# Row maxima of an attention group in two halves of two heads, and weight loads behind a later row-max transfer

### What does this kernel compute?

```python
q_for_k = q_lat @ wqk_w.T + wqk_b
att = jnp.einsum('bhql,bhkl->bhqk', q_for_k, k_lat) * L ** (-0.5)
att = jnp.where(causal[None, None], att, -jnp.inf)
att = jax.nn.softmax(att, axis=-1)
y_lat = jnp.einsum('bhqk,bhkl->bhql', att, v_lat)
...
h = jax.nn.silu(g) * u
yo = jnp.einsum('tei,ehi->teh', h, down_w)
```

### What does the change do?

Each group's sixteen row maxima are reduced, transposed, cast and sent in two halves of two heads, each half with its own `rowmaxT` buffer and its own semaphores. The list of maximum tiles goes by halves and has 12 tiles in place of 11; the ten score tiles are reordered in the same way. The first half's transpose stands two maximum tiles behind the half's last one, the second half's where the single one stood. Scores stand one piece earlier behind the maxima (`MAX_LEAD` 2 for 3), and the first values piece behind score tile 8 in place of 6. The weight loads move from the groups 13, 14 and 15 (numbered from 0) to 14 and 15; ScalarE's first load also waits until the second half's row of group 14 is in, and its tenth for that of group 15. Five weights are split in group 14 and eleven in group 15, in place of seven and nine.

```diff
+EARLY_LOADS = 9
...
-ST_TILES = ([[(h, 0, 0)] for h in range(GH)]
-            + [[(h, 1, 0), (h, 3, T - P)] for h in range(GH)]
-            + [[(h, 2, 0), (h + 1, 2, T - 2 * P)] for h in (0, 2)])
+ST_TILES = [tile for h in (0, 2) for tile in
+            ([(h, 0, 0)], [(h + 1, 0, 0)], [(h, 1, 0), (h, 3, T - P)], [(h + 1, 1, 0), (h + 1, 3, T - P)],
+             [(h, 2, 0), (h + 1, 2, T - 2 * P)])]
...
-MAX_TILES = ([(3, h, 1) for h in range(GH)] + [(2, h, 1) for h in range(GH)]
-             + [(1, 0, 2), (1, 2, 2)] + [(0, 0, 4)])
+MAX_TILES = [tile for h in (0, 2) for tile in
+             ((3, h, 1), (3, h + 1, 1), (2, h, 1), (2, h + 1, 1), (1, h, 2), (0, h, 2))]
 NMX = len(MAX_TILES)
+HALF_MX, HALF_ST = NMX // 2, ST_UNITS // 2
...
-MAX_LEAD = 3
+MAX_LEAD = 2
...
-            extras += [(0.00, ("values", g - 1, 1)), (0.00, ("maxT", g)),
+            extras += [(0.00, ("values", g - 1, 1)), (0.00, ("maxT", g, 1)),
                        (0.00, ("values", g - 1, 3)), (0.00, ("values", g - 1, 2)),
...
                 main.append(("max", g + 1, u))
+                if u == HALF_MX + 1:
+                    main.append(("maxT", g + 1, 0))
             if 0 <= u - MAX_LEAD + 1 < ST_UNITS:
                 main.append(("score", g, u - MAX_LEAD + 1))
-                if u - MAX_LEAD + 1 == 6:
+                if u - MAX_LEAD + 1 == HALF_ST + 3:
                     main.append(("values", g, 0))
...
-            extras += [(0.35 + 0.10 * k, ("stage", k)) for k in range(5)]
         if g == NG - 2:
             extras += [(0.02 + 0.15 * k, ("scatter", 0, 5 + k)) for k in range(3)]
-            extras += [(0.30 + 0.07 * k, ("stage", 5 + k)) for k in range(7)]
-            extras += [(0.05 + 0.13 * k, ("weights", k)) for k in range(7)]
+            extras += [(0.06 + 0.06 * k, ("stage", k)) for k in range(EARLY_LOADS)]
+            extras += [(0.35 + 0.13 * k, ("weights", k)) for k in range(5)]
         if g == NG - 1:
-            extras += [(0.05 + 0.10 * k, ("stage", 12 + k)) for k in range(4)]
-            extras += [(0.08 + 0.10 * k, ("weights", 7 + k)) for k in range(5)]
-            extras += [(0.72 + 0.08 * k, ("weights", 12 + k)) for k in range(4)]
+            extras += [(0.02 + 0.05 * k, ("stage", EARLY_LOADS + k)) for k in range(NE - EARLY_LOADS)]
+            extras += [(0.05 + 0.10 * k, ("weights", 5 + k)) for k in range(4)]
+            extras += [(0.45 + 0.08 * k, ("weights", 9 + k)) for k in range(7)]
...
-        def sp_maxT(sp, g):
-            sp.wait_ge(maxT_ready, g + 1)
-            sp.dma_start(qstack[g % NSTACK][96:97, :, :].rearrange("o h (i t) -> o (h i) t", t=P).bitcast(F32),
-                         rowmaxT[:].bitcast(F32)).then_inc(maxrow_in[g % NSTACK], 16)
+        def sp_maxT(sp, g, x):
+            sp.wait_ge(maxT_ready, 2 * g + x + 1)
+            row = qstack[g % NSTACK][96:97, 2 * x:2 * x + 2, :].rearrange("o h (i t) -> o (h i) t", t=P)
+            sp.dma_start(row.bitcast(F32), rowmaxT[x][:].bitcast(F32)).then_inc(maxrow_in[g % NSTACK][x], 16)
...
-        def pe_maxT(pe, g):
-            bank = bank_to_fill(pe, ("maxT", g))
-            pe.wait_ge(mx_red, NMX * (g + 1))
-            nc.tensor.transpose(bank[0:NT * GH, 0:P], rowmax[:], ident[:]).then_inc(filled, 1)
+        def pe_maxT(pe, g, x):
+            bank = bank_to_fill(pe, ("maxT", g, x))
+            pe.wait_ge(mx_red, NMX * g + HALF_MX * (x + 1))
+            nc.tensor.transpose(bank[0:NT * GH // 2, 0:P], rowmax[:, 2 * x:2 * x + 2, :], ident[:]).then_inc(filled, 1)
 
         def pe_score(pe, g, u):
 
-            if u == 0:
-                wait_maxrow(pe, g)
+            if u % HALF_ST == 0:
+                wait_maxrow(pe, g, u // HALF_ST)
...
         def act_stage(act, k):
             if k == 0:
                 wait_latents_done(act)
+                wait_maxrow(act, NG - 2, 1)
+            if k == EARLY_LOADS:
+                wait_maxrow(act, NG - 1, 1)
             wait_weights_room(act, k)
             nc.scalar.dma_start(weight_raw(k), io["experts"][k]).then_inc(w_in[k], 16)
```

More of the change, by code:

```diff
@@ L110, in attention_pieces @@
                *both("rope_sum", 3)]
-    pieces += spread_over([("max", 0, u) for u in range(NMX)] + [("maxT", 0)],
+    pieces += spread_over([("max", 0, u) for u in range(HALF_MX + 2)] + [("maxT", 0, 0)]
+                          + [("max", 0, u) for u in range(HALF_MX + 2, NMX)] + [("maxT", 0, 1)],
                           [(0.40, ("rope_parts", 3, 0)), (0.45, ("rope_parts", 3, 1)), (0.68, ("xnorm", "norm1", 1)),
@@ L295, in build_program @@
         qstack, kstack = ([stacks[x, p] for p in range(NSTACK)] for x in "qk")
-        rowmaxT = sb(att, "rowmaxT", [NT * GH, P], F32R)
+        rowmaxT = [sb(att, f"rowmaxT{x}", [NT * GH // 2, P], F32R) for x in range(2)]
         val = sb(att, "val", [P, NT, NH, L])
@@ L353, in build_program @@
         q_in = [sem(f"q_in{p}") for p in range(NSTACK)]
-        maxrow_in = [sem(f"maxrow_in{p}") for p in range(NSTACK)]
+        maxrow_in = [[sem(f"maxrow_in{p}_{x}") for x in range(2)] for p in range(NSTACK)]
         mx_mm, mx_red, maxT_ready = sem("mx_mm"), sem("mx_red"), sem("maxT_ready")
@@ L399, in wait_k_stack, with wait_maxrow @@
             eng.wait_ge(k_in[g % NSTACK], 16 * K_DMAS * (g // NSTACK + 1))
-        def wait_maxrow(eng, g):
-            eng.wait_ge(maxrow_in[g % NSTACK], 16 * (g // NSTACK + 1))
+        def wait_maxrow(eng, g, x):
+            eng.wait_ge(maxrow_in[g % NSTACK][x], 16 * (g // NSTACK + 1))
         def wait_read(eng, name):
@@ L415, in wait_read @@
             elif kind == "maxT":
-                eng.wait_ge(maxT_ready, n + 1)
+                eng.wait_ge(maxT_ready, 2 * n + name[2] + 1)
             elif kind == "renorm":
@@ L948, in dve_max @@
         def dve_max(dve, g, u):
-            if g >= 1 and u == 0:
-                dve.wait_ge(filled, fills[("maxT", g - 1)] + 1)
+            if g >= 1 and u % HALF_MX == 0:
+                dve.wait_ge(filled, fills[("maxT", g - 1, u // HALF_MX)] + 1)
             i, h0, heads = MAX_TILES[u]
@@ L957, in dve_max, with dve_maxT @@
                                     AX_X, ALU.max).then_inc(mx_red, 1)
-        def dve_maxT(dve, g):
-            bank = filled_bank(dve, ("maxT", g))
+        def dve_maxT(dve, g, x):
+            bank = filled_bank(dve, ("maxT", g, x))
             if g >= 1:
-                wait_maxrow(dve, g - 1)
-            nc.vector.tensor_copy(rowmaxT[:], bank[0:NT * GH, 0:P]).then_inc(maxT_ready, 1)
+                wait_maxrow(dve, g - 1, x)
+            nc.vector.tensor_copy(rowmaxT[x][:], bank[0:NT * GH // 2, 0:P]).then_inc(maxT_ready, 1)
         def dve_renorm(dve, g):
```

### What did one profiled run look like?

How to read it: one execution, slowest core, us unless ns; L and a number is a source line. 1 busy time by engine, 2 the same in 40 slices (tenths; PEclk the granted TensorE clock), 3 DMA queues, 4 the chain that set the end, 5 groups by cost and what they waited for, 6 DMA issues and landing times. The chain is left out here.

```text
span 635.9 us, 11650 instructions
## 1 busy us (share of the span) xinstructions
PE 541.1 (85%) x3814; PEld 428.6 (67%) x3814; DVE 420.0 (66%) x916; ACT 271.8 (43%) x529; POOL 258.9 (41%) x250
## 2 busy tenths in 40 slices
PE   4668999979999799999977888899993599999950
PEld 3456666656776576766655545888993599999940
DVE  6776665767779956788674758458841267864872
ACT  2121245434453444544432638376661256565310
POOL 6824341371323503323077624030377256601773
PEclk9787799989999999999977855899998699999995
DMA  7369769778595994988859644354682579854642
GB/s 243 97 83 116 99 132 175 143 144 142 81 181 111 161 148 70 183 134 121 147 123 259 205 143 141 125 166 167 183 261 104 180 215 287 254 186 147 186 131 76
DMA packets 71896, 99.36 MB, mean 156 GB/s; under 512 B 8320, under 2 KB 51872, under 8 KB 71840
## 3 DMA queue, kind: packets, MB, share of 16 engines
q1 hardware_dynamic: 62336, 72.66, 53.6%
q0 software_dynamic: 6912, 18.88, 9.7%
q10 hardware_dynamic: 2592, 7.08, 3.3%
HBM read 35.55 MB, written 37.75 MB: 115 GB/s over the span
## 5 line engine op out<-in xcount | busy, mean ns | idle before, releaser
L955 DVE TENSOR_REDUCE rowmax<-bank 128x1 f32<-128x512 f32 (+3 forms) x176 | 107.9, 635 | 58.0 <-PE bank L674 57.6
L809 ACT ACTIVATE probs<-bank 128x512 f32<-128x512 f32 x160 | 93.4, 599 | 104.1 <-PE bank L695 94.7
L1382 PE MATMUL bank<-wall,xb_hi 128*128 (+1 forms) x512 | 97.9, 289 | 5.2 <-DVE xb_lo L1332 2.6
L693 PE MATMUL bank<-qstack,kstack 97*128 97x512 f32 (+3 forms) x256 | 93.6, 418 | 8.9 <-ACT probs L809 5.0
L672 PE MATMUL bank<-kstack,qstack 96*128 96x512 f32 (+3 forms) x256 | 94.9, 415 | 5.7 <-DVE rowmax L955 5.2
L547 POOL TENSOR_TENSOR prod<-prod 128x512 f32<-128x512 f32 x28 | 35.1, 1276 | 149.4 <-DVE prod L936 149.4
L1283 POOL DMA_INDIRECT xg_dram<-xrow,slot x64 | 64.5, 1008 | 62.1 <-DVE slot L1248 43.5
L1382 PEld LDWEIGHTS bank<-wall,xb_hi 128*128 128x128 f32 x512 | 81.2, 195 | 7.1 <-issue 7.0
L1382 PE MATMUL bank<-wall,xb_lo 128*128 (+1 forms) x256 | 73.3, 286 | 0.0
L672 PEld LDWEIGHTS bank<-kstack,qstack 96*128 96x128 f32 x256 | 54.8, 217 | 25.5 <-DVE rowmax L955 16.0
L1396 DVE TENSOR_TENSOR hs<-bank,hs 128x256 f32<-128x256 f32 x64 | 26.9, 421 | 68.0 <-ACT hs L1391 67.8
(11 more groups left out here) (177 smaller groups left out, 1153.9 us busy)
## 6 DMA issues: line engine op xcount, KB each, us to landing
xg_dram<-zrow SPq DMA_DIRECT2D x48, 256.0 KB, 8.9
xg<-xg_dram SPq DMA_DIRECT2D x48, 256.0 KB
y_dram<-ysb SPq DMA_DIRECT2D x48, 256.0 KB, 2.8
qstack<-qlat_hi SPq DMA_DIRECT2D x32, 256.0 KB, 7.6
kstack<-krope_hi SPq DMA_DIRECT2D x64, 128.0 KB, 5.0
wraw<-in_experts ACTq DMA_DIRECT2D x18, 384.0 KB, 4.7
qstack<-qlat_lo SPq DMA_DIRECT2D x16, 256.0 KB, 9.2
kstack<-krope_lo SPq DMA_DIRECT2D x32, 128.0 KB, 4.6
```

Of the source, the lines that this page charges most:

```text
L693: nc.tensor.matmul(bank[:, col:col + T - P * j], kstack[g % NSTACK][:, h, j * P:(j + 1) * P], qstack[g % NSTACK][:, h, j * P:T], start=Tru ...
L809: nc.scalar.activation(probs[:, k % P_SLOTS, :], st_banks[k % 3][:], ACT.Exp, scale=SCORE_SCALE).then_inc(st_exp, 1)
L955: nc.vector.tensor_reduce(rowmax[:, h0:h0 + heads, i], mx_banks[k % 2][:, 0:heads * width].rearrange("p (h w) -> p h w", h=heads), AX_X, A ...
L1382: mm = nc.tensor.matmul(bank[:, k * GU:(k + 1) * GU], lhs, moving(n, k, first, offsets), start=(j == 0), stop=(j == len(terms) - 1))
```

### How fast was the old version?

| what | value |
|---|---|
| time, median of 3 runs | 635.99 us (634.6 to 637.18) |
| the profiled execution's own time | 637.76 us |
| its span | 635.9 us |
| TensorE busy | 541.1 us (85%) |
| VectorE busy | 420.0 us (66%) |
| ScalarE busy | 271.8 us (43%) |
| GpSimd busy | 258.9 us (41%) |
| first and last row-max transpose start | 65.2 and 375.9 us |
| first and last weight load issued | 341.4 and 407.2 us |

### Did it help?

The edit cost 2.4% of the run time.

The changed kernel took 651.81 us (median of 4 runs, 651.25 to 653.19) beside 636.59 us for the kernel before (4 runs, 634.6 to 638.37). The ratio is 1.0243, 95% interval 1.0208 to 1.0279: about 15 us slower. The profiled execution has a span of 649.4 us, 13.5 us more than before. Some executions of a kernel fall into a slower state of the chip; every ratio leaves those out, so it need not be that of the medians beside it.

What follows compares the result with a forecast made beforehand. TensorE was taken to bound the kernel in attention. The terms, 4.8 - 5 - 3.7 - 4 - 2 + 2, made about -8 us, giving 628 us with a range of 617 to 637 us.

Steps and rivals of the forecast that it cites:

- VectorE has room: In attention, VectorE was to take 16 added reductions and 16 casts of 274 ns; no time was charged for them.
- Half of the idle time before the transposes goes, 5 us: In front of TensorE's row-max transposes, half of 9.4 us idle time may go with the split: about 5 us won.
- Sixteen more transposes cost 4.8 us: On TensorE in attention, 16 added row-max transposes at the 300 ns mean cost 4.8 us.
- halving alone is about even: Splitting the row maxima in attention: 4.8 us of added transposes against about 5 us of idle time removed.
- The wait for the row-max transfer, 3.7 us, goes: Scores' wait on TensorE goes with the first half sent early: 2.7 us in the last groups, about 1 us earlier.
- The blocked exponential, 4 us, goes: In the thirteenth group, the first weight load blocks an exponential on ScalarE; loading one group later wins some 4 us.
- 2 us of clock come back: Near the end of attention, a steadier TensorE may get back part of the low clock: 2 us won.
- less 2 us in the last group: Last group: eleven weight casts instead of nine on ScalarE and a wait for the second half's row, charged 2 us.
- The named way to the slower side: Weights not ready for the first expert product, while extra transposes and bank hand-overs hold TensorE: 641 us; slower side's chance 0.14.

### Why was the prediction wrong?

The forecast was 628 us, 8 us faster than before; measured was 651.81 us, 15 us slower (ratio 1.0243, 1.0208 to 1.0279).

**The main cause.** Side pieces (routing, normalisation, placing and the work that runs beside them, put between the tiles of an attention group) came to stand ahead of row-max reductions late in a group, because the change lengthened the list on which they are placed by fractions and moved the maxima to its end. TensorE then waited for those reductions: it stood idle 31.7 us for 15.1 us at the matmuls that form the scores for the maxima (20.5 us for 5.7 us) and at the transposes of the maxima (11.2 us for 9.4 us), and the granted clock over groups 1 to 12 went from 0.99 to 0.95. With every side piece put back behind the maximum it stood behind, and halves, tile orders and loads left as changed, the kernel took 1.0023 of the time before (0.9992 to 1.0054). With only VectorE's own side pieces moved ahead in the kernel before, and nothing else of the change, the kernel took 1.0239 (1.0185 to 1.0294).

Step by step:

- **"VectorE has room"**, for the added casts and reductions, is the step that failed. VectorE was busy 66% of the span before and after, and the 16 casts and 16 reductions did fit. But the sum had no term for the order of VectorE's queue. A reduction that TensorE needed stood behind 3.6 us of routing, in a trace in which the engine's share of the span is that of before.
- **Half of the idle time before the transposes goes, 5 us.** It did not: 9.4 us before, 11.2 us after. What was late at the transpose was the reductions themselves, and they became later. With the side pieces put back it fell to 0.6 us, but TensorE then waited for the reductions one step earlier, 16.9 us at the maximum matmuls: 17.5 us in all for 15.1 us before.
- **Sixteen more transposes cost 4.8 us.** Right: the transposes took 9.5 us of busy time for 4.8 us. That halving alone is about even is borne out as far as the noise allows: with the new order but one transpose and one transfer for each group the kernel took 1.024 of the time before (1.015 to 1.033), with the halves 1.0243.
- **The wait for the row-max transfer, 3.7 us, goes.** Right: of TensorE's idle time in front of the score matmuls, which subtract that row, 3.9 us had been this wait, and none of it is left; in all it fell from 8.9 to 1.0 us.
- **The blocked exponential, 4 us, goes, and 2 us of clock come back, less 2 us in the last group.** Right in part. The blocked exponential is gone, the last three groups took 59.1 us for 70.5 us, and the mean clock there was 0.68 for 0.64. Alone, the later loads made the kernel faster by 0.74% (0.45% to 1.04%), 4.7 us, near the 4 us of the forecast's three terms together. Beside the halves they brought nothing that could be measured: with the halves and the loads as before the kernel took 1.0192 of the time before (1.0125 to 1.0259), the whole change 1.0243. Most of the 11.4 us won in the last three groups is not theirs either: with the halves and the loads as before these groups took 62.5 us. Why the two parts overlap there was not found.
- **The clock** was counted only where it was already low. It was the other way round that mattered: around the stalls for reductions it stood at 1.2 GHz for about 24 us of groups 1 to 12, for about 7 us before, and the busy time of these groups rose by 9.5 us, of which about 4 us are the extra transposes (an estimate from twelve groups at 0.3 us each).
- **The named way to the slower side** was weights that come too late, at 641 us. That is not what happened: TensorE's wait at the first expert product was 4.7 us for 2.6 us, and it ended with VectorE's split of the input and not with a weight.

What stays open is how the loss divides among the side pieces. With VectorE's own pieces alone put behind their old maxima the changed kernel took 1.0207 of the time before (1.0158 to 1.0255), with all pieces without TensorE work 1.0081 (1.004 to 1.0122), with all pieces 1.0023. Yet VectorE's own alone, moved ahead in the kernel before, cost the whole loss. So the pieces are not independent; that any one late piece ahead of a reduction can hold the same tile up would explain it, but was not tried piece by piece. That GpSimd's subtractions, which made small VectorE operations wait, make the difference between the first two is read from the trace of one group and fits both runs, but those two kernels differ in other pieces as well, so it is not shown by itself. Nor was it tried what a well placed list would win over the kernel before; with all side pieces put back, the changed kernel took 640.81 us, 6.8 us more than the kernel before with the later loads alone (634.0 us).

### What carries over to other kernels?

Where side work is placed by a fraction of a list, any change of the list's length or of the order in it is a change of every engine's queue. Before predicting, write out the queue of the engine that feeds the bottleneck around its last hand-over of each round, and see what came to stand ahead of it. VectorE's busy share, 66% before and after, said nothing about that; the idle time in front of TensorE's instructions, by releaser, did.

### What did the runs show of the hardware?

Two things were not expected.

Small VectorE operations were held up by GpSimd. In the changed kernel two routing steps of group 6 took 1.31 and 1.18 us (from 205.51 and 207.23 us), where the same two steps took 0.17 and 0.18 us in the third routing, at 382.67 and 383.26 us. The GpSimd operations beside them, in the timeline:

```profile
204.26 2.51 POOL L551 TENSOR_TENSOR prod<-prod 128x512 f32<-128x512 f32 x2 [18.67 <-DVE prod L940]
207.12 1.26 POOL L558 TENSOR_TENSOR qrope_lo<-prod,qrope_hi 128x512 fp32r<-128x512 f32 x1 [0.35 <-ACT qrope_hi L797]
```

They end at 206.77 and 208.38 us, the two routing steps at 206.82 and 208.41 us: a step starts, waits for the GpSimd operation and ends with it. A reduction and a cast, which read one operand, from a bank that TensorE had written, ran through the first of them at 0.68 and 0.27 us. In the profile such a wait counts as VectorE's busy time, not as idle time. The Trainium skill, page "SBUF — State Buffer", section "SBUF: two separate sides", says that VectorE and GpSimd share a pair of ports as an exclusive lock: of a VectorE operation with two inputs in SBUF and a GpSimd operation that reads SBUF, the one that starts first holds the pair for its whole instruction, and the other is blocked. The trace agrees: both GpSimd operations had started first. The kernel before has such steps as well (1.31 us at 197.84 us), but behind the reductions that TensorE waits for next. Of the 3.6 us of routing that held TensorE up for 2.31 us in group 6, some 2.1 us are this waiting (an estimate: 1.31 + 1.18 us against 0.17 + 0.18 us), so without it little of that stall would be left.

And stalls of a few microseconds had a price beyond themselves. Over groups 1 to 12 the granted clock stood at the lower level, 1.2 GHz, for about 7 us in the kernel before (139.5 to 143.0 and 221.5 to 225.0 us, read in steps of 0.5 us) and for about 24 us in the changed one (140.0 to 146.5, 211.5 to 218.5, 232.0 to 239.0 and 303.5 to 307.0 us). At each of these stretches TensorE had stood still for a reduction just before or at its start: before for 3.33 and 3.32 us, after for 3.44, 2.31, 3.77 and 2.31 us. The long stalls, behind normalisation above all, have their like in the kernel before, in front of the transposes; the two of 2.31 us, behind routing, are new. The mean clock fell from 0.99 to 0.95, and returned to 0.99 when the side pieces were put back.
